# BiDAF without loops and half a batch apart; small PEER operations moved to GpSimd and ScalarE

### What does this kernel compute?

```python
# PEER: 8 heads, 64 x 64 keys, top 10
q = (x @ Wq + bq).reshape(B, S, N_HEADS, D_QUERY)
q1, q2 = (q[..., :DQ_HALF], q[..., DQ_HALF:])
s1 = jnp.einsum('bshd,nd->bshn', q1, K1)
s2 = jnp.einsum('bshd,nd->bshn', q2, K2)
v1, i1 = jax.lax.top_k(s1, TOPK)
v2, i2 = jax.lax.top_k(s2, TOPK)
all_scores = (v1[..., :, None] + v2[..., None, :]).reshape(B, S, N_HEADS, TOPK * TOPK)
vals, best = jax.lax.top_k(all_scores, TOPK)
scores = jax.nn.softmax(vals, axis=-1)
h = jnp.einsum('bsd,bshkd->bshk', x, w_down)
h = jax.nn.gelu(h, approximate=False) * scores
out = jnp.einsum('bshk,bshkd->bsd', h, w_up)

# BiDAF: c is the normed x, q the context
cq = jnp.einsum('bcd,bqd,d->bcq', c, q, w_cq) + b_cq
s = (c @ w_c + b_c)[:, :, None] + (q @ w_q + b_q)[:, None, :] + cq
a = jax.nn.softmax(s, axis=2)
c2q_att = jnp.einsum('bcq,bqd->bcd', a, q)
b_att = jax.nn.softmax(jnp.max(s, axis=2), axis=1)
q2c_att = jnp.einsum('bc,bcd->bd', b_att, c)[:, None, :]
x = jnp.concatenate([c, c2q_att, c * c2q_att, c * q2c_att], axis=-1)
z = x @ W_l.T + b_l
```

### What does the change do?

In PEER the layer norm of a tile and the candidate sums are made by GpSimd at the head of each tile's list, the exponentials are made head by head with their sums accumulated by ScalarE, and VectorE's reduction for these sums goes. In BiDAF all loops are written out; the streams take alternate batches, and each engine's list for a step mixes the first half of batch h with the second half of batch h-1. The projection is split into three parts.

```diff
+                for h in range(NQ):
+                    ins = nc.scalar.activation(ew[:, h, :], ew[:, h, :], ACT.Exp, accum_out=es[:, h, :])
+                ins.then_inc(exp_out, 1)
-                nc.scalar.activation(ew[:], ew[:], ACT.Exp).then_inc(exp_out, 1)
...
@@ PEER, gpsimd @@
+            def norm(t):
+                wait(pool, xt_done, t)
+                nc.gpsimd.tensor_scalar(xn[:], x_all[:, t, :], mean[:, t, :], rstd[:, t, :], ALU.subtract,
+                                        ALU.mult).then_inc(xn_ready, 1)
+
+            def candidates(t):
+                pool.wait_ge(halves_done, t + 1)
+                wait(pool, code_ready, t)
...
+                    ins = nc.gpsimd.tensor_tensor(
+                        dst[:, :, off:off + na * nb].rearrange("p r (a b) -> p r a b", b=nb),
+                        one[:, :, a:a + na].unsqueeze(3).broadcast_to((P, rows, na, nb)),
+                        two[:, :, 0:nb].unsqueeze(2).broadcast_to((P, rows, na, nb)), ALU.add)
...
             def macro(t, par):
+                if there(t + 2):
+                    norm(t + 2)
+                if there(t + 1):
+                    candidates(t + 1)
                 for n in range(NCH):
                     if n < NCH - AHEAD:
                         hots(t, par, n + AHEAD)
@@ PEER, vector: norm and candidates go @@
+            def best_eight(t):
                 dve.wait_ge(cand_ready, t + 1)
...
-                steps.link(nc.vector.tensor_reduce(es[:], ew[:], AX.X, ALU.add))
@@ BiDAF @@
-        def each(eng, parts):
-            def pair(n):
-                for part in parts:
-                    for z in streams:
-                        part(z, n, NS * n + z.k)
-            pair(0)
-            with eng.Fori(1, B // NS) as n:
-                pair(n)
+        def halves(steps):
+            for h in range(B + 2):
+                for part, back in steps:
+                    b = h - back
+                    if 0 <= b < B:
+                        part(streams[b % NS], b // NS, b)
...
-            each(pe, [turn, row, scores, top, turn_prob, attend, col, q2c, project])
+            halves([(turn_prob, 1), (col, 1), (turn, 0), (attend, 1), (q2c, 1), (row, 0), (project_a, 1), (scores, 0),
+                    (project_ca, 1), (top, 0), (project_c, 1)])
...
-                nc.scalar.activation(z.cT[:].rearrange("p c s -> p (c s)"), z.p0[:], ACT.Copy)
                 nc.scalar.activation(z.qT[:].rearrange("p c s -> p (c s)"), z.p1[:, 0:DC * CTX], ACT.Copy).then_inc(z.t_used, 1)
+                nc.scalar.activation(z.cT[:].rearrange("p c s -> p (c s)"), z.p0[:], ACT.Copy).then_inc(z.c_used, 1)
...
-            each(act, [take, exps, eexp, take_prob, take_a])
+            halves([(take_prob, 1), (take, 0), (take_a, 1), (exps, 0), (eexp, 0)])
...
-                for t in range(TT):
-                    xt = x_all[:, b * TT + t, :]
-                    ins = nc.vector.tensor_tensor(xt, z.z[:, t, :], xt, ALU.add)
-                ins.then_inc(z.z_used, 1)
+                xt = x_all[:, b * TT:(b + 1) * TT, :]
+                nc.vector.tensor_tensor(xt, z.z[:], xt, ALU.add).then_inc(z.z_used, 1)
...
-            each(dve, [norm, moments, make_m, make_row, rowmax, find_top, normalise, batch_row, product, take_col, make_wad, add])
+            norm(streams[0], 0, 0)
+            halves([(take_col, 1), (make_m, 0), (add, 2), (make_row, 0), (make_wad, 1), (product, 1), (norm, -1), (rowmax, 0),
+                    (moments, 2), (normalise, 0), (find_top, 0), (batch_row, 0)])
```

More of the change, by code:

```diff
@@ L924, in peer_stage @@
         x_used = sem("x_used")
+        roots_ready = sem("roots_ready")
         step = sem("step")
@@ L1154, in split @@
                 steps.link(nc.gpsimd.tensor_copy(parts[0:SEL, par, 2, :], rest[0:SEL, 1, :]))
+            def norm(t):
[5 more added lines that the diff above has]
+                wait(pool, code_ready, t)
+                dst, one, two = (x.rearrange("p k h n -> p (k h) n") for x in (cand[:], ranks[:, 0], ranks[:, 1]))
+                rows = 2 * NQ
+                off = 0
+                a = 0
+                while a < TOP:
+                    nb = PAIRS[a]
+                    na = sum(x == nb for x in PAIRS)
+                    ins = nc.gpsimd.tensor_tensor(
+                        dst[:, :, off:off + na * nb].rearrange("p r (a b) -> p r a b", b=nb),
+                        one[:, :, a:a + na].unsqueeze(3).broadcast_to((P, rows, na, nb)),
+                        two[:, :, 0:nb].unsqueeze(2).broadcast_to((P, rows, na, nb)), ALU.add)
+                    off += na * nb
+                    a += na
+                ins.then_inc(cand_ready, 1)
             def hots(t, par, n):
@@ L1166, in first @@
             def first():
+                pool.wait_ge(roots_ready, 1)
+                norm(0)
+                norm(1)
+                candidates(0)
                 for n in range(AHEAD):
@@ L1185, in _ @@
             dve.wait_ge(loaded, 16 * NLOAD)
-            steps.link(nc.vector.tensor_copy(count[:], iota[:].unsqueeze(2).broadcast_to((P, P, 2))))
+            nc.vector.tensor_copy(count[:], iota[:].unsqueeze(2).broadcast_to((P, P, 2))).then_inc(roots_ready, 1)
+            dve.wait_ge(roots_ready, 1)
             nc.vector.memset(cand[:, 0, :, NPAIR:NPAD], LOW)
@@ L1189, in _ @@
             steps.again()
[L1191 to L1194, removed]
             def hots(t, par, n):
@@ L1245, in halves @@
                     nc.vector.tensor_copy(ranks[:, 1, 1, :, 0:TOP], besti[:, 1:2 * NQ:2, 0:TOP]).then_inc(halves_done, 1)
[L1247 to L1263, removed]
+            def best_eight(t):
                 dve.wait_ge(cand_ready, t + 1)
-            def best_eight():
                 for h in range(NQ):
@@ L1328, in first @@
             def first():
-                norm(0)
-                norm(1)
                 for a in range(0, 2 * NQ, 4):
                     halves(0, a, a + 4)
-                candidates(0)
-                best_eight()
+                best_eight(0)
                 next_eight()
@@ L1347, in macro @@
                     add(t - 2)
-                if there(t + 2):
-                    norm(t + 2)
                 for n in range(NCH):
@@ L1361, in macro @@
                     if there(t + 1):
-                        if n == 0:
-                            candidates(t + 1)
                         if n == 1:
-                            best_eight()
+                            best_eight(t + 1)
                         if n == 2:
@@ L1441, in __init__ @@
                 self.t_used = r.sem(f"t_used{k}")
+                self.c_used = r.sem(f"c_used{k}")
                 self.m_ready = r.sem(f"m_ready{k}")
@@ L1491, in store @@
                 sp.wait_ge(loaded, 16 * NLOAD)
-                tiles = bass.ds(b * TT, TT)
+                tiles = slice(b * TT, (b + 1) * TT)
                 sp.dma_start(rows[:, tiles, :], x_all[:, tiles, :]).then_inc(x_out, 16)
@@ L1499, in fetch @@
                 sp.dma_start(z.q[0:CTX, :], d["ctx"][b]).then_inc(z.q_in, 16)
[L1500 to L1506, removed]
+            for h in range(B + 2):
+                if h < B:
+                    fetch(streams[h % NS], h // NS, h)
+                if 0 <= h - 2 < B - NS:
+                    store(streams[h % NS], (h - 2) // NS, h - 2)
             sp.wait_ge(x_out, 16 * (B - NS))
@@ L1540, in scores @@
                 pe.wait_ge(z.m_ready, n + 1)
+                pe.wait_ge(z.c_used, n + 1)
                 for t in range(TT):
@@ L1581, in q2c, with project_a, project_ca, project_c @@
                 mm.then_inc(z.q2c_done, 1)
-            def project(z, n, b):
-                pe.wait_ge(z.wad_ready, n + 1)
+            def project_a(z, n, b):
                 pe.wait_ge(z.a_used, n + 1)
+                for t in range(TT):
+                    tile = z.p3[:, t * D:(t + 1) * D]
+                    for c in range(DC):
+                        nc.tensor.matmul(tile, z.aT[:, c, t * P:(t + 1) * P], wl[:, DC + c, :], start=(t == 0 and c == 0), stop=False)
+            def project_ca(z, n, b):
                 pe.wait_ge(z.ca_ready, n + 1)
                 for t in range(TT):
[L1588 to L1592, removed]
+                    tile = z.p3[:, t * D:(t + 1) * D]
+                    for c in range(DC):
+                        nc.tensor.matmul(tile, z.caT[:, c, t * P:(t + 1) * P], wl[:, 2 * DC + c, :], start=False, stop=False)
+            def project_c(z, n, b):
+                pe.wait_ge(z.wad_ready, n + 1)
+                for t in range(TT):
+                    tile = z.p3[:, t * D:(t + 1) * D]
+                    for c in range(DC):
+                        mm = nc.tensor.matmul(tile, z.cT[:, c, t * P:(t + 1) * P], z.wad[:, c, :], start=False,
+                                              stop=(t == TT - 1 and c == DC - 1))
                 mm.then_inc(z.z_done, 1)
-            each(pe, [turn, row, scores, top, turn_prob, attend, col, q2c, project])
```

(18 more changed lines are left out.)

### What did one profiled run look like?

How to read it: one execution, slowest core, us unless ns; L and a number is a source line. 1 busy time by engine, 2 the same in 40 slices (tenths; PEclk the granted TensorE clock), 3 DMA queues, 4 the chain that set the end, 5 groups by cost and what they waited for, 6 DMA issues and landing times. The chain is left out here.

```text
span 3889.9 us, 93119 instructions
## 1 busy us (share of the span) xinstructions
PE 3336.4 (86%) x33694; PEld 2822.4 (73%) x33695; DVE 2759.0 (71%) x10928; ACT 1156.3 (30%) x2660; POOL 1993.4 (51%) x2200
## 2 busy tenths in 40 slices
PE   6999957875798998989999989878887888599998
PEld 4777735554688888888888888845564667599998
DVE  6666634556999999999999999768885443533333
ACT  1344435442222222222222222146663111122221
POOL 4444335540766666666666666768882000133332
PEclk8999969987899999999999999989997886699999
DMA  5444334442000000000000000045441002566665
GB/s 152 106 113 107 97 91 120 119 110 100 2 2 2 2 2 2 2 2 2 2 2 2 2 2 2 2 126 128 127 125 40 24 24 100 152 184 178 187 177 139
DMA packets 256102, 277.73 MB, mean 71 GB/s; under 512 B 44002, under 2 KB 200674, under 8 KB 255202
## 3 DMA queue, kind: packets, MB, share of 16 engines
q1 hardware_dynamic: 242081, 253.69, 22.8%
q0 software_dynamic: 13632, 18.91, 3.2%
HBM read 187.63 MB, written 72.29 MB: 67 GB/s over the span
## 5 line engine op out<-in xcount | busy, mean ns | idle before, releaser
L1163 POOL TENSOR_TENSOR peer_hot_v<-peer_hot_e,peer_parts 80x512 bf16<-80x512 bf16 x768 | 1045.0, 1386 | 456.4 <-DVE peer_hot_e L1202 443.2
L1008 PE MATMUL peer_ps_u<-peer_up,peer_g 128*128 128x256 f32 x2048 | 544.8, 414 | 0.6 <-DVE x_all L1319 0.6
L989 PEld LDWEIGHTS peer_ps_h<-peer_xnT,peer_down 128*128 128x128 f32 x4096 | 507.0, 195 | 17.0 <-DMA peer_down<-in_peer_down 2.5
L989 PE MATMUL peer_ps_h<-peer_xnT,peer_down 128*128 128x128 f32 x4096 | 506.9, 278 | 2.2 <-DMA peer_down<-in_peer_down 2.2
L999 PE MATMUL peer_ps_w<-peer_hot_v,peer_hot_u 80*128 80x32 bf16 x12288 | 347.7, 177 | 173.1 <-DVE peer_g L1214 111.7
L999 PEld LDWEIGHTS peer_ps_w<-peer_hot_v,peer_hot_u 80*128 80x128 bf16 x12288 | 336.5, 97 | 197.0 <-DVE peer_hot_u L1206 123.0
L1008 PEld LDWEIGHTS peer_ps_u<-peer_up,peer_g 128*128 128x128 f32 x2048 | 402.1, 206 | 56.7 <-issue 1.0
L1086 ACT ACTIVATE peer_g<-peer_ps_h 128x512 f32<-128x512 f32 x256 | 152.8, 597 | 904.8 <-PE peer_ps_h L989 904.7
L1206 DVE TENSOR_TENSOR peer_hot_u<-peer_count,peer_uvT 80x2048 bf16<-80x2048 bf16 x256 | 344.8, 1347 | 0.0
L2058 POOL DMA_INDIRECT moe_xg<-moe_xn_rows,moe_source x71 | 70.4, 991 | 420.7 <-DVE moe_target L2165 389.6
L2064 POOL DMA_INDIRECT out<-moe_y,moe_target x71 | 113.0, 1592 | 311.9 <-DVE moe_y L2195 308.9
(11 more groups left out here) (362 smaller groups left out, 6974.1 us busy)
## 6 DMA issues: line engine op xcount, KB each, us to landing
moe_w<-in_moe_w SPq DMA_DIRECT2D x142, 512.0 KB
causal_qs<-causal_qscratch SPq DMA_DIRECT2D x32, 384.0 KB, 3.9
cross_qs<-cross_qscratch SPq DMA_DIRECT2D x32, 384.0 KB, 3.7
band_qs<-band_qscratch SPq DMA_DIRECT2D x32, 384.0 KB, 4.0
moe_w<-in_moe_w SPq DMA_DIRECT2D x8, 1024.0 KB, 11.8
causal_qscratch<-causal_part SPq DMA_DIRECT2D x32, 192.0 KB, 2.6
causal_kscratch<-causal_part SPq DMA_DIRECT2D x32, 192.0 KB, 2.0
causal_ks<-causal_kscratch SPq DMA_DIRECT2D x32, 192.0 KB, 4.2
```

The lines of the kernel that those rows point to most:

```text
L989: mm = nc.tensor.matmul(ps_h[:, n % 2, k * P:(k + 1) * P], down[:, c, 4 * n + k, :], xnT[:, par, c, :], start=(c == 0), stop=(c == DC - 1))
L1008: mm = nc.tensor.matmul(ps_u[:], g[:, par, v, :], up[:, v, :], start=(v == 0), stop=(v == EV - 1))
L1163: ins = nc.gpsimd.tensor_tensor(hot_v[0:SEL, n % RING, part], hot_e[0:SEL, n % RING], w, ALU.mult)
```

### What were the times without the change?

| | before |
|---|---|
| time, median of 3 (range) | 3894.4 us (3894.11 to 3904.38) |
| profiled execution: own time, span | 3891.91 us, 3889.9 us |
| PE / VectorE / GpSimd / ScalarE busy | 3336.4 / 2759.0 / 1993.4 / 1156.3 us |
| granted TensorE clock, mean | 0.921 |
| PEER | from about 970 to about 2500 us |
| BiDAF | from about 2970 to about 3260 us |

### What did the forecast say?

The prediction took VectorE to bound PEER and TensorE, in order, to bound BiDAF: 3894 less 40 us in PEER and 42 us in BiDAF gives 3812 us, with a range from 3772 to 3856 us.

### Did it help?

The kernel now needs 2.8% less time.

The changed kernel takes 3789.8 us (median of 4, 3786.29 to 3792.58) against 3896.7 us before: a ratio of 0.9722, with a 95% interval of 0.9705 to 0.9739, or about 107 us less.

The account below looks back on a forecast made before the run.

Parts of the forecast that it names:

- TensorE, in order, limits BiDAF; 3.8 us of waits and some 4 us of lower clock per pair can be had: BiDAF: TensorE busy 35.8 of 40 us at clock 0.77; 3.8 us idle, 2.7 and about 1.3 us lost to clock per pair.
- Of these 7.8 us per pair 6.5 are got, less 10 us for a half batch that runs alone at each end: BiDAF: 6.5 us gained per pair, 52 us over eight pairs, less 10 us for the ends, so 42 us.
- The loop boundary goes, too: BiDAF: the change takes the loop boundary away; no separate size was given, within the 6.5 us expected per pair.
- VectorE sets PEER's pace; 1.8 us per tile come off and 1.3 are kept, 40 us: PEER: normalisation, five candidate sums and a reduction leave VectorE, about 1.8 us per tile; 1.3 kept over 31 tiles, 40 us.
- The other side: PEER: GpSimd delivers products 5 us late in each of 31 tiles, costing 155 us, so 3950 us; slower had chance 0.04.

### Why was the prediction right in direction, and small by a quarter?

The prediction was 3812 us, from 40 us in PEER and 42 us in BiDAF; 3789.8 us was measured, inside its range of 3772 to 3856. The two parts gave 39.6 and 67.0 us.

**Main cause.** Most of the gain is BiDAF's: TensorE's stretch there went from 268.3 to 201.3 us. Of these 67.0 us, 31.0 were waits between products, and 36.0 were time that the products lose at the lower clock. The waits went because one batch's projection and transposes now cover the other's chain through ScalarE and VectorE. The higher clock came with the order: with the projection's three parts put back together at the end of each step, the same products took 227.6 us in place of 199.0 and the kernel 3828.6 us. A kernel with about as much idle time (15.8 us, against 17.2), but with the parts left apart, kept the clock at 1.00 in the middle of the stage and took 3804.4 us.

**TensorE, in order, limits BiDAF; 3.8 us of waits and some 4 us of lower clock per pair can be had.** Right in kind, and a little small in both sizes: per pair TensorE idled 4.2 us (33.3 over eight), and its products took 29.4 us (235.0 over eight), against 23.8 us for two batches at the higher clock throughout, so 5.6 us were clock. The prediction did not say what holds the clock, only that heavy products would stand between light ones and between waits. The runs separate these two in part. With the old order and the loops written out, the norm made a pair ahead took 11.6 us of waiting away, yet the kernel got slower, 3867.0 us against 3848.7, as the clock over the stage went from 0.87 to 0.73. The 2.2 us wait at each pair's start was gone, but one among the light products had grown from 0.3 to 1.2 us. In the new order the clock held at 1.00 with 0.9 us of waiting in every step. So the amount of waiting alone does not set the clock here. The Trainium skill, "TensorE: Matmul & The Clock Gate", section "HAM oscillation — how this bites in real kernels", puts the fall of the clock down to gaps in which TensorE is idle; its example has DMA waits of several us, longer than any wait quoted here. Whether the bunched light products alone let the clock fall, or only with the short waits among them, and which of their features counts (few columns, one stationary row, small weights), was not tried.

**Of these 7.8 us per pair 6.5 are got, less 10 us for a half batch that runs alone at each end.** The 6.5 us is the term that was mis-sized, and the reason why BiDAF gave 67 us in place of 42. Before, a pair took 33.5 us (268.3 over eight). In the middle of the changed stage a batch takes 11.9 us, so two take 23.8, with TensorE never idle and the clock at 1.00: 9.8 us less per pair, some 78 over eight. Nothing was kept back, and there was more to gain than the 7.8. The ends cost what was set aside for them: sixteen batches at 11.9 us are 190.2 us, and the stage took 201.3, so 11.1 us went there. Of these, 8.8 are products that took longer (199.0 us in all), as the clock stayed at 0.50 for the first 20.7 us, a cost that the prediction did not name.

**The loop boundary goes, too.** It was worth nothing by itself in waits: with the loops written out alone TensorE idled 35.1 us, against 33.3 before. The kernel was 17 us faster all the same than with PEER's part alone, by a better clock, and the cause of that stays open.

**VectorE sets PEER's pace; 1.8 us per tile come off and 1.3 are kept, 40 us.** The pace is right: VectorE's busy time between the first and the last one-hot fell by 38.4 us, nearly the whole gain of PEER, and its idle time hardly changed. The sum was right (39.6 us), but by luck, as its terms were not. By the busy time of their groups the three operations took 27.9 (sums), 12.9 (norm) and 7.5 us (reduction) of VectorE, 48.3 us or 1.5 per tile; five sums were priced at 1.2 us by their length, and occupy 0.87. Too large a price met too small a share kept: 1.3 of 1.5 stayed, not 1.3 of 1.8. What was lost on the way was put down to TensorE's slack and to GpSimd's queue. The trace has it in VectorE's own busy time: its 80x2048 one-hots, some of which now run beside GpSimd's sums, took 4.6 us more than before; the rest was not traced. With the sums alone put back on VectorE, PEER took 1500.6 us from the first to the last one-hot, against 1490.2 with the whole change, so they are worth 10.4 us, and the norm and the reduction together 29.2. That is more than the 20.4 us that the two had taken: with them gone and the sums still on VectorE, its 80x512 one-hots also took 8.9 us less than before, and why was not tried.

**The other side: GpSimd, held at the head of its queue by the sums, makes VectorE and TensorE wait.** It did not come: between 1450 and 1650 us GpSimd waited 3.4 us for the searches, and its idle time before the one-hot products fell from 60.5 to 41.4 us. ScalarE's eight exponentials with their sums, 98 us of its time over the run, cost nothing that the trace shows.

### What carries over to other kernels?

Where TensorE's clock changes within a stage, compare its busy time on the same records before and after: what is left of the stretch is waiting, and the two need different cures. Heavy products spread among light ones can be worth as much as the waits that they fill. After taking a wait away, read the whole list of waits again: here one of 2.2 us went, another grew by 0.9 us among the light products, and the kernel was slower. Price the steady step and the ends of a new order each for itself. Price an operation by its group's busy time divided by its count, not by the length of one, and ask of work moved to GpSimd which VectorE operations will run beside it.

### What was not expected of the hardware?

- With the norm made a pair ahead, TensorE's idle time in BiDAF fell from 35.1 to 23.5 us, and yet its same 1088 records went from 219.7 to 255.1 us, and the clock over the stage from 0.87 to 0.73. A wait of 2.2 us at each pair's start had gone, and one of 0.3 us among the light products had become 1.2.
- In the old order two pairs in a row, with the same list and about the same waits, ran at a clock of 0.94 and of 0.76 and took 30.8 and 36.0 us.
- A one-hot comparison of 80x512 on VectorE lasts 0.42 us, and 0.41 or 0.53 beside GpSimd's f32 sums; one of 80x2048 lasts 1.21 us, itself beside GpSimd's bf16 products, and 1.31 or 1.37 beside the sums. The Trainium skill, "SBUF — State Buffer", section "Who interferes with whom", says that a VectorE instruction with two SBUF inputs contends with a GpSimd instruction that reads SBUF. The trace agrees that they do not always run free of each other, with 0.1 to 0.2 us of delay here.
- GpSimd needed 1.25 us for the 128x256 normalisation, against 0.40 on VectorE, and 0.59 us for a sum that took VectorE 0.24. ScalarE's sum over an exponential is a second instruction of 0.19 us, as long as the exponential of 128x10 itself (0.20).
